# DVE averages the second image, the first pair's projection stands one step sooner, and a pair's values are placed behind the next pair's keys

## The chip, the cores and the metric

One core of one Trainium2 chip. The metric is the device time of one execution in microseconds (us); lower is better. Engines are named as in the profile: PE (TensorE matmuls) and PEld (its weight loads), DVE (VectorE), ACT (ScalarE), POOL (GpSimd), SP (SyncE, which issues DMAs). L245 is line 245 of the kernel before.

## The reference

Eight images of 16 x 16 positions and 128 channels pass through four layers in float32, each image for itself:

- layer 0: group norm over 16 groups, then attention over all 256 positions and a residual;
- layer 1: attention inside rows of 16 positions;
- layer 2: attention over all 256 positions with 16 query and key channels;
- layer 3: multi-head attention with averaged keys and values, which is the layer of this change.

Layer 3, cut to what matters:

```python
qt = conv1x1(x, w_q, b_q).reshape(BS * 8, H * W, -1)           # 8 heads, 16 channels each
xp = avg_pool_3x3_s2_same(x)                                   # 16x16 -> 8x8, divided by the valid count
kt = conv1x1(xp, w_k, b_k).reshape(BS * 8, H * W // 4, -1)
vt = conv1x1(xp, w_v, b_v).reshape(BS * 8, H * W // 4, -1)
attn = softmax(einsum('bnd,bmd->bnm', qt, kt) / 4)
out = conv1x1(einsum('bnm,bmd->bnd', attn, vt).reshape(BS, H, W, -1), w_o, b_o)
return out + x
```

## The kernel before, in words

Channels lie on the 128 partitions; `xT[g]` holds image g as 128 channels by 256 positions and each layer's output is added into it. The work is cut into steps such as ("o", 2, 3), the layer-2 output of image 3. A table gives each step a distance to the step before it, and sorting by start plus image number gives one list, `sequence`. Every engine walks this one list and issues its own share of each step in that order, so a step that stands early in the list stands early on every engine. PSUM banks are handed out round robin in the same order (`place`): a tile waits until the tile eight places ahead of it in the order has been drained.

The steps of layer 3 for image g:

- **pool**: five dependent element-wise operations average `xT[g]` to 8 x 8 into `poolT` (L312 to L321, on POOL; `poolW` is scratch). They wait until DVE has added layer 2's output to `xT[g]` (the "o" step, L511).
- **kv**, once for a pair of images (here pair 0 is images 0 and 1, up to pair 3): PE projects keys and values of the pair (L684, L685), ACT copies the keys to `kT` (L366) and DVE then the values to `vt` (L565).
- **q**: PE projects the queries (L688), ACT copies them (L371).
- On SP, in the kv step: the keys go out to DRAM (`k_rows`, L245), the values too (`v_rows`, L247), and when the keys have landed, eight DMAs read them back into `kdiag` in block-diagonal form (L256), then two DMAs read the values back into `vdiag` (L260). There are two `kdiag` buffers, one per pair in turn; and one `vdiag` per pair. SP does this in order, one thing after the other, and waits on the spot.
- **scores3**: PE needs all eight key DMAs of the pair (L699, 8 matmuls an image), DVE takes the maxima and subtracts them (L518, L520), ACT exponentiates (L408); **share3**: DVE sums and inverts (L527, L530) and POOL scales (L300); **probT3**: PE transposes (L708), ACT copies (L412); **pv**: PE needs the pair's `vdiag` (L720); **x** turns the input back (L730), **y** is the output projection (L737) and DVE adds (L575), after which SP stores.

Before the change kv of pair 0 stands right behind q of image 0, and POOL averages all eight images.

Of the kernel before, what the change touches and what calls it, by code (L numbers as in the profile page):

```python
# [6 lines left out]
IMAGES, SIDE, C = 8, 16, 128  # L7
TOK = SIDE * SIDE
TILES = TOK // 128
# [3 lines left out]
HEADS, DH = 8, 16  # L13
PSIDE = SIDE // 2
# [4 lines left out]
PAIR = 2  # L19
# [5 lines left out]
IMAGES_AT_ONCE = 2  # L25
BIG = float(2 ** 100)
KEY_BUFFERS = 2


def constants():  # L30
# [47 lines left out]
def build(nc, x, packs, out):  # L78
# [7 lines left out]
    with ctx:  # L86
# [3 lines left out]
        def sem(name):  # L90
            return ctx.enter_context(nc.semaphore(name))
# [59 lines left out]
        sequence.insert(sequence.index(("qk", 1, 0)), ("setup", 1, 0))  # L151
        sequence.insert(sequence.index(("qk", 0, 1)), ("group var", 0, HALF))
        sequence.remove(("kv", 3, 0))
        sequence.insert(sequence.index(("q", 3, 0)) + 1, ("kv", 3, 0))


        order = [("xT", 0, 0), ("xT", 0, 2)]
# [27 lines left out]
        def wait_filled(eng, kind, layer, g=0):  # L185

            eng.wait_ge(filled[place[kind, layer, g] % BANKS], count(kind, layer, g))

        def wait_drained(eng, kind, layer, g=0):

            eng.wait_ge(drained[place[kind, layer, g] % BANKS], count(kind, layer, g))

        def view(ap, n):
            return ap.rearrange("p (n f) -> p n f", n=n)
# [8 lines left out]
        s_windows, s_turn = sem("windows_spread"), sem("window_step")  # L203
        s_max, s_inv, s_scaled = (sem(n) for n in ("max_ready", "inv_ready", "prob_scaled"))
        s_pool, s_xb = sem("pool_step"), sem("output_bias_added")
        s_key_rows = sem("key_channels_ready")
        s_keys_out, s_vals_out = ([sem(f"{n}_in_dram{i}") for i in range(IMAGES // PAIR)] for n in ("keys", "values"))
        s_keys, s_vals = ([sem(f"{n}_placed{i}") for i in range(IMAGES // PAIR)] for n in ("keys", "values"))
# [20 lines left out]
        def clear_kdiag(eng, n):  # L229
# [2 lines left out]
            at = n % (QUARTERS // KEY_BUFFERS) * size  # L232
            eng.memset(kdiag[n // (QUARTERS // KEY_BUFFERS)][:, at:at + size, :, :], 0.0).then_inc(s_zero, 1)  # L233

        @block.sync
        def _(sp):
            for g in range(0, IMAGES, 4):
                sp.dma_start(x_all[:, g:g + 2], x_v[:, g:g + 2]).then_inc(s_x[g], 16)
            sp.dma_start(packed[W0][:, :], packs[W0][0]).then_inc(s_packed[W0], 16)
            for step, layer, g in sequence:  # L240
                if step == "kv":
                    i = g // PAIR

                    sp.wait_ge(s_key_rows, i + 1)
                    sp.dma_start(k_dram[i], kT[i][:, :]).then_inc(s_keys_out[i], 16)  # L245
                    wait_drained(sp, "kv", 3, g)
                    sp.dma_start(v_dram[i], vt[i][:, :]).then_inc(s_vals_out[i], 16)  # L247
                    if i == 0:
                        sp.wait_ge(s_zero, QUARTERS + IMAGES // PAIR)
                    if i >= KEY_BUFFERS:  # L250
                        for t in range(TILES):
                            wait_filled(sp, f"scores{t}", 3, PAIR * (i - KEY_BUFFERS) + PAIR - 1)
                    sp.wait_ge(s_keys_out[i], 16)
                    rows = k_dram[i].rearrange("(c e) n -> e c n", e=DH)
                    for c in range(HEADS):
                        sp.dma_start(kdiag[i % KEY_BUFFERS][DH * c:DH * c + DH, c, :, :], rows).then_inc(s_keys[i], 16)  # L256
                    sp.wait_ge(s_vals_out[i], 16)
                    rows = v_dram[i].rearrange("(j m) (c e) -> (m c) j e", m=HEADS, e=DH)
                    for c2 in range(2):
                        sp.dma_start(vdiag[i][KEYS * c2:KEYS * c2 + KEYS, :, c2, :], rows).then_inc(s_vals[i], 16)  # L260
                if step == "y":
                    wait_drained(sp, "y", 3, g)
                    sp.dma_start(out_v[g], y[g][:, :, :]).then_inc(s_y, 16)
            sp.wait_ge(s_y, 16 * IMAGES)

        @block.gpsimd
        def _(pool):
            nc.gpsimd.memset(neg_half[:, :], -0.5).then_inc(s_half, 1)
            pool.wait_ge(s_half, 1)
            for n in range(EARLY, QUARTERS - LATE):  # L270
                clear_kdiag(nc.gpsimd, n)
            for n in range(2):

                wait_drained(pool, "group var", 0, n * HALF)
                at = slice(n * HALF, (n + 1) * HALF)
                nc.gpsimd.tensor_tensor(var_gn[:, at], var_gn[:, at], neg_half[:, :], ALU.pow).then_inc(s_rstd, 1)

            pool.wait_ge(s_packed[W12], 16)
            pool.wait_ge(s_packed[W0], 16)
            for w, gate in (("w1v", "gamma1"), ("w2v", "gamma2")):  # L280
                nc.gpsimd.tensor_scalar(part[w], part[w], part[gate], None, ALU.mult).then_inc(s_gated, 1)
            for late in range(QUARTERS - LATE, QUARTERS):
                clear_kdiag(nc.gpsimd, late)
            for i in range(IMAGES // 2):
                nc.gpsimd.memset(vdiag[i][:, :, :, :], 0.0).then_inc(s_zero, 1)
            for step, layer, g in sequence:
                if step == "turn":

                    pool.wait_ge(s_turn, TURN_STEPS * (g + 1))
                    shape = [128, TILES, STRIPS, STRIP]  # L290
                    nc.gpsimd.tensor_tensor(windows[g].rearrange("p t (s k) -> p t s k", s=STRIPS),  # L291
                                            turned[g][:, :, :].unsqueeze(2).broadcast_to(shape),
                                            part["strip_rows"].unsqueeze(1).unsqueeze(3).broadcast_to(shape), ALU.mult)\
                        .then_inc(s_windows, 1)
                if step == "share3":

                    pool.wait_ge(s_inv3, 2 * (g + 1))
                    for t in range(TILES):
                        p = view(prob[g][:, t, :], HEADS)
                        nc.gpsimd.tensor_tensor(p, p, inv[g][:, t, :].unsqueeze(2).broadcast_to([128, HEADS, KEYS]), ALU.mult)\  # L300
                            .then_inc(s_share3, 1)
                if step == "xb":

                    wait_filled(pool, "scores1", 3, g)
                    nc.gpsimd.tensor_scalar(xb[g], xT[g][:, :], part["bo3"], None, ALU.add).then_inc(s_xb, 1)
                if step == "pool":

                    wait_drained(pool, "o", 2, g)
                    xi = xT[g][:, :].rearrange("p (h w) -> p h w", w=SIDE)
                    w, p = poolW[g], poolT[g // 2][:, g % 2, :, :]  # L310
                    first = g * POOL_STEPS
                    nc.gpsimd.tensor_tensor(w[:, :, :], xi[:, :, 0::2], xi[:, :, 1::2], ALU.add).then_inc(s_pool, 1)  # L312
                    pool.wait_ge(s_pool, first + 1)
                    nc.gpsimd.tensor_tensor(w[:, :, 0:PSIDE - 1], w[:, :, 0:PSIDE - 1], xi[:, :, 2::2], ALU.add)\
                        .then_inc(s_pool, 1)
                    pool.wait_ge(s_pool, first + 2)
                    nc.gpsimd.tensor_tensor(p, w[:, 0::2, :], w[:, 1::2, :], ALU.add).then_inc(s_pool, 1)
                    pool.wait_ge(s_pool, first + 3)
                    nc.gpsimd.tensor_tensor(p[:, 0:PSIDE - 1, :], p[:, 0:PSIDE - 1, :], w[:, 2::2, :], ALU.add).then_inc(s_pool, 1)
                    pool.wait_ge(s_pool, first + 4)  # L320
                    nc.gpsimd.tensor_tensor(p, p, view(inv_count, PSIDE), ALU.mult).then_inc(s_pool, 1)  # L321

        @block.scalar
        def _(act):
# [97 lines left out]
        def _(dve):  # L422
# [124 lines left out]
            for step, layer, g in sequence:  # L547
# [12 lines left out]
                if step == "kv":  # L560
                    if g == 0:
                        dve.wait_ge(s_packed[W3], 16)
                    wait_filled(dve, "kv", 3, g)
                    dve.wait_ge(s_key_rows, g // PAIR + 1)
                    nc.vector.tensor_tensor(vt[g // PAIR][:, :], psum("kv", 3, g)[:, PAIR * PTOK:PAIR * PTOK + C], part["bv3"], ALU.add)\  # L565
                        .then_inc(*drained_by("kv", 3, g))
                if step == "scores3":
                    for t in range(TILES):
                        scores3(g, t)
# [9 lines left out]
        def _(pe):  # L579
# [99 lines left out]

            def keys_values3(g):  # L680

                pe.wait_ge(s_pool, (g + 2) * POOL_STEPS)
                ps, pooled = begin("kv", 3, g), poolT[g // PAIR][:, :, :, :].rearrange("p i h w -> p (i h w)")
                mm(ps[:, 0:PAIR * PTOK], part["w3k"], pooled, start=True, stop=True)  # L684
                mm(ps[:, PAIR * PTOK:PAIR * PTOK + C], pooled, part["w3v"], start=True, stop=True).then_inc(*filled_by("kv", 3, g))  # L685
# [161 lines left out]
```

## Time and profile before

| what | before |
|---|---|
| three runs, us | 138.91, 139.18, 140.83 (median 139.18) |
| the profiled execution | 138.04 |
| its span, first to last instruction | 136.2 |
| mean granted TensorE clock | 0.997 |
| PE, DVE, ACT, POOL busy | 121.5, 91.3, 76.1, 59.7 |

The profiled execution takes 1.8 us more than its span (138.04 against 136.2). Times inside the profile count from the span's start. Busy shares are averages over stages with different limits, so the table alone does not tell what a stage waits for; the chain of waits and the timeline of each engine do.

### The profile page before, as it was taken

To read this page: it belongs to the slowest core of one execution; us is meant where nothing else is said; L and a number is where in the kernel's file an instruction comes from. 1 tells how busy PE (TensorE), PEld (TensorE's weight loads), DVE (VectorE), ACT (ScalarE), POOL (GpSimd) and SP (SyncE) were. 2 spreads that over 40 slices of the span, in tenths; PEclk is the share of its full clock that TensorE was granted. 3 is DMA by queue.
4 is the path that set the end of the run, shared out by engine and by line. 5 is a ranking of instruction groups with operands and counts; after the bars stand their busy time and mean duration, and the time that the engine had idled before them with its cause. 6 is when DMAs were issued, how large, how long until landed. Compare 5 with 4: busy or idle time off the path is not lost.

```text
span 136.2 us, 3586 instructions
## 1 busy us (share of the span) xinstructions
PE 121.5 (89%) x1391; PEld 90.1 (66%) x1391; DVE 91.3 (67%) x212; ACT 76.1 (56%) x226; POOL 59.7 (44%) x88
## 2 busy tenths in 40 slices
PE   6785999999999999999989993958959999989990
PEld 4464999997776677767668892413315676878990
DVE  5776696999532554588978622669699999950072
ACT  0435445599956548558796752143516476597420
POOL 8941992000000131321038888702365666889400
PEclk9999999999999999999999999999999999999998
DMA  3950000000000000000000024445463500000046
GB/s 94 329 162 0 0 5 2 0 2 0 0 0 5 0 5 0 0 5 0 0 0 0 25 78 112 90 128 82 135 99 116 82 0 5 5 0 5 5 118 190
DMA packets 19104, 6.41 MB, mean 47 GB/s; under 512 B 9360, under 2 KB 18960, under 8 KB 19088
## 3 DMA queue, kind: packets, MB, share of 16 engines
q1 hardware_dynamic: 17456, 4.92, 15.2%
q10 hardware_dynamic: 1632, 1.27, 3.2%
q8 instruction: 11, 0.18, 0.6%
q14 instruction: 5, 0.04, 0.1%
HBM read 4.61 MB, written 1.57 MB: 45 GB/s over the span
## 4 chain that ended last, share of the span: by engine, by line
PE 54%; DVE 32%; DMA 4%; issue 3%; ACT 3%; POOL 1%; ACTq 0%; DVEq 0%
PE bank L677 11%; DVE prob L520 8%; PE bank L622 8%; DVE negmax L518 7%; DVE inv L527 5%; PE bank L720 4%; DMA x_all<-in_x_dram 4%; DVE prob L491 4%; PE bank L661 3%; PE bank L674 3%; PE bank L615 3%; PE bank L737 3%; DVE negmax L482 3%; PE bank L607 3%; PE bank L608 3%
## 5 line engine op out<-in xcount | busy, mean ns | idle before, releaser
L360 ACT ACTIVATE prob<-bank,negmax 128x256 f32<-128x256 f32 (+1 forms) x48 | 19.4, 414 | 16.8 <-DVE negmax L482 16.6
L300 POOL TENSOR_TENSOR prob<-prob,inv 128x512 f32<-128x512 f32 x16 | 16.3, 1042 | 15.5 <-DVE inv L530 15.5
L408 ACT ACTIVATE prob<-prob 128x512 f32<-128x512 f32 x16 | 10.1, 631 | 19.3 <-DVE prob L520 19.3
L699 PE MATMUL bank<-kdiag,qT 128*32 128x512 f32 x128 | 15.4, 597 | 5.9 <-issue 5.9
L291 POOL TENSOR_TENSOR probT<-turned,packed 128x256 f32<-128x256 f32 x8 | 4.9, 612 | 35.5 <-DVE turned L502 35.5
L677 PE MATMUL bank<-probT,v 128*128 128x256 f32 x64 | 16.9, 387 | 0.4 <-issue 0.4
L508 DVE SCALAR_TENSOR_TENSOR xT<-bank,packed,xT 128x256 f32<-128x256 f32 x16 | 7.6, 483 | 13.0 <-PE bank L677 8.3
L622 PE MATMUL bank<-packed,xT 128*128 128x128 f32 x96 | 15.6, 287 | 0.2 <-ACT prob L360 0.2
L622 PEld LDWEIGHTS bank<-packed,xT 128*128 128x128 f32 x96 | 13.2, 191 | 2.1 <-issue 1.2
L677 PEld LDWEIGHTS bank<-probT,v 128*128 128x128 f32 x64 | 11.1, 190 | 3.1 <-issue 2.2
L720 PEld LDWEIGHTS bank<-probT,vdiag 128*32 128x32 f32 x512 | 11.4, 112 | 2.6 <-issue 2.6
L482 DVE TENSOR_REDUCE negmax<-bank 128x2 f32<-128x512 f32 (+1 forms) x24 | 12.5, 522 | 0.3 <-PE bank L651 0.3
L518 DVE TENSOR_REDUCE negmax<-bank 128x8 f32<-128x512 f32 x16 | 10.6, 661 | 3.2 <-PE bank L699 3.2
L720 PE MATMUL bank<-probT,vdiag 128*32 128x32 f32 x512 | 12.0, 199 | 0.3 <-ACT probT L412 0.3
L699 PEld LDWEIGHTS bank<-kdiag,qT 128*32 128x32 f32 x128 | 3.7, 109 | 12.6 <-issue 12.6
L491 DVE TENSOR_TENSOR prob<-prob,inv 128x512 f32<-128x512 f32 x16 | 11.5, 720 | 0.6
L520 DVE TENSOR_TENSOR prob<-bank,negmax 128x512 f32<-128x512 f32 x16 | 11.1, 691 | 0.6
L233 POOL MEMSET kdiag<- 128x4096 f32 x3 | 10.5, 3512 | 0.1
L395 ACT ACTIVATE probT<-bank 128x512 f32<-128x512 f32 x16 | 9.2, 634 | 1.6 <-PE bank L661 1.6
L360 ACT ACTIVATION_READ_ACCUMULATOR prob<-bank,negmax 128x1 f32 x48 | 9.8, 205 | 0.0
L661 PE MATMUL bank<-packed,prob 128*128 128x128 f32 x64 | 9.6, 275 | 0.2 <-DVE prob L491 0.2
L527 DVE TENSOR_REDUCE inv<-prob 128x16 f32<-128x1024 f32 x8 | 9.6, 1202 | 0.0
(90 smaller groups left out, 233.4 us busy)
## 6 DMA issues: line engine op xcount, KB each, us to landing
kdiag<-k_rows SPq DMA_DIRECT2D x32, 64.0 KB, 2.4
out_dram<-x_all SPq DMA_DIRECT2D x8, 128.0 KB, 2.0
x_all<-in_x_dram SPq DMA_DIRECT2D x2, 256.0 KB, 4.1
x_all<-in_x_dram ACTq DMA_DIRECT2D x2, 256.0 KB, 5.5
vdiag<-v_rows SPq DMA_DIRECT2D x8, 64.0 KB, 2.9
packed<-in_pack_dram ACTq DMA_DIRECT2D x1, 321.0 KB, 5.8
k_rows<-kT SPq DMA_DIRECT2D x4, 64.0 KB, 2.3
v_rows<-vt SPq DMA_DIRECT2D x4, 64.0 KB, 1.9
```

Of the source, the lines that this page charges most:

```text
L300: nc.gpsimd.tensor_tensor(p, p, inv[g][:, t, :].unsqueeze(2).broadcast_to([128, HEADS, KEYS]), ALU.mult)\
L360: last = nc.scalar.activation(prob[g][:, t, 0:keys], psum("scores", layer, g)[:, keys * t:keys * t + keys], ACT.Exp, bias=negmax[g][:, t, ...
L482: nc.vector.tensor_reduce(out=negmax[g][:, :, 0], in_=view(psum("scores", layer, g)[:, 0:TILES * keys_of(layer)], TILES), op=ALU.max, axis ...
L491: nc.vector.tensor_tensor(p, p, inv[g][:, :, 0:1].broadcast_to([128, TILES, TOK]), ALU.mult).then_inc(s_scaled, 1)
L518: nc.vector.tensor_reduce(out=negmax[g][:, t, :], in_=s3, op=ALU.max, axis=AX.X, negate=True).then_inc(s_max3, 1)
L520: nc.vector.tensor_tensor(view(prob[g][:, t, :], HEADS), s3, negmax[g][:, t, :].unsqueeze(2).broadcast_to([128, HEADS, KEYS]), ALU.add)\
L527: nc.vector.tensor_reduce(out=inv[g][:, :, :], in_=prob[g][:, :, :].rearrange("p t (c m) -> p t c m", c=HEADS), op=ALU.add, axis=AX.X).the ...
L622: last = mm(ps[:, C * t:C * t + C], xT[g][:, 128 * t:128 * t + 128], part[f"w{layer}v"], start=True, stop=True)
L661: last = transpose(ps[:, TOK * k + 128 * t:TOK * k + 128 * t + 128], prob[g][:, t, 128 * k:128 * k + 128], ident)
L677: last = mm(ps[:, 0:TOK], vals[:, k, :], probT[g][:, 0, TOK * k:TOK * k + TOK], start=k == 0, stop=k == TILES - 1)
L699: last = mm(ps[STRIP * s:STRIP * s + STRIP, :].rearrange("p (c m k) -> p c k m", c=HEADS, m=HKEY), qT[g][:, 0, HTOK * j:HTOK * j + HTOK], ...
L720: last = mm(ps[STRIP * p:STRIP * p + STRIP, at:at + HTOK], vdiag[g // 2][:, HEADS * (g % 2) + j, :, :].rearrange("p c e -> p (c e)"), prob ...
```

## The change

Three edits:

1. `POOLED_BY_DVE = 1`: image 1's five averaging operations are issued by DVE, with their own semaphore; POOL keeps the other seven images. The pool step of image 1 keeps its place in the list, so on DVE it stands behind the maxima of layer 2's image 7 and ahead of the update of `xT[2]`. The five operations now stand in a helper, `average`.
2. kv of pair 0 moves ahead of ("o", 2, 3). Before, ("o", 2, 3), ("probT", 2, 5) and ("q", 3, 0) stood between.
3. On SP the values are no longer placed with their pair's keys. `place_keys(i)` is followed by `place_values(i - 1)`; the last pair's values follow at the end. Within `place_values` the write to DRAM and the read back stand together.

```diff
+POOLED_BY_DVE = 1
...
         sequence.remove(("kv", 3, 0))
-        sequence.insert(sequence.index(("q", 3, 0)) + 1, ("kv", 3, 0))
+        sequence.insert(sequence.index(("o", 2, 3)), ("kv", 3, 0))
...
+        def average(eng, ops, g, step, first):
+
+            xi = xT[g][:, :].rearrange("p (h w) -> p h w", w=SIDE)
+            w, p = poolW[g], poolT[g // 2][:, g % 2, :, :]
+            ops.tensor_tensor(w[:, :, :], xi[:, :, 0::2], xi[:, :, 1::2], ALU.add).then_inc(step, 1)
+            eng.wait_ge(step, first + 1)
...
+            ops.tensor_tensor(p, p, view(inv_count, PSIDE), ALU.mult).then_inc(step, 1)
...
+            def place_keys(i):
+
+                sp.wait_ge(s_key_rows, i + 1)
+                sp.dma_start(k_dram[i], kT[i][:, :]).then_inc(s_keys_out[i], 16)
...
+                sp.wait_ge(s_keys_out[i], 16)
+                rows = k_dram[i].rearrange("(c e) n -> e c n", e=DH)
+                for c in range(HEADS):
+                    sp.dma_start(kdiag[i % KEY_BUFFERS][DH * c:DH * c + DH, c, :, :], rows).then_inc(s_keys[i], 16)
+
+            def place_values(i):
+
+                wait_drained(sp, "kv", 3, PAIR * i)
+                sp.dma_start(v_dram[i], vt[i][:, :]).then_inc(s_vals_out[i], 16)
+                sp.wait_ge(s_vals_out[i], 16)
+                rows = v_dram[i].rearrange("(j m) (c e) -> (m c) j e", m=HEADS, e=DH)
+                for c2 in range(2):
+                    sp.dma_start(vdiag[i][KEYS * c2:KEYS * c2 + KEYS, :, c2, :], rows).then_inc(s_vals[i], 16)
...
-                    sp.wait_ge(s_key_rows, i + 1)
-                    sp.dma_start(k_dram[i], kT[i][:, :]).then_inc(s_keys_out[i], 16)
-                    wait_drained(sp, "kv", 3, g)
-                    sp.dma_start(v_dram[i], vt[i][:, :]).then_inc(s_vals_out[i], 16)
...
+                    place_keys(i)
+                    if i > 0:
+                        place_values(i - 1)
+                    if i == IMAGES // PAIR - 1:
+                        place_values(i)
...
-                if step == "pool":
-
+                if step == "pool" and g != POOLED_BY_DVE:
                     wait_drained(pool, "o", 2, g)
...
+                    average(pool, nc.gpsimd, g, s_pool, (g - (g > POOLED_BY_DVE)) * POOL_STEPS)
...
+                if step == "pool" and g == POOLED_BY_DVE:
+                    wait_drained(dve, "o", 2, g)
+                    average(dve, nc.vector, g, s_pool_dve, 0)
...
-                pe.wait_ge(s_pool, (g + 2) * POOL_STEPS)
+                if g == 0:
+                    pe.wait_ge(s_pool_dve, POOL_STEPS)
+                pe.wait_ge(s_pool, (g + 1) * POOL_STEPS)
```

How the three edits move instructions, on the three engines that the prediction speaks of. On SP, the DMAs of layer 3 before; the numbers behind the names count pairs (of `kdiag`, the two buffers):

```order
L245 DMA k_rows0<-kT0 128x128
L247 DMA v_rows0<-vt0 128x128
L256 DMA kdiag0<-k_rows0 16x8x128 x8
L260 DMA vdiag0<-v_rows0 64x16x16 x2
L245 DMA k_rows1<-kT1 128x128
```

and now:

```order
L259 DMA k_rows1<-kT1 128x128
L268 DMA kdiag1<-k_rows1 16x8x128 x8
L273 DMA v_rows0<-vt0 128x128
L277 DMA vdiag0<-v_rows0 64x16x16 x2
L259 DMA k_rows2<-kT2 128x128
L268 DMA kdiag0<-k_rows2 16x8x128 x8
L273 DMA v_rows1<-vt1 128x128
L277 DMA vdiag1<-v_rows1 64x16x16 x2
L259 DMA k_rows3<-kT3 128x128
L268 DMA kdiag1<-k_rows3 16x8x128 x8
```

The write of the values has moved from the place between the keys' write and the keys' read back to a place behind the next pair's key reads.

On PE around kv of pair 0 before (the numbers are those of the banks and images):

```order
L661 MATMUL bank7<-packed0,prob4 128x128 x4
L677 MATMUL bank0<-probT3,v3 128x256 x2
L661 MATMUL bank1<-packed0,prob5 128x128 x4
L688 MATMUL bank2<-xT0,packed4 128x256
L684 MATMUL bank3<-poolT0,packed4 128x128
L685 MATMUL bank3<-packed4,poolT0 128x128
```

and now:

```order
L677 MATMUL bank7<-packed0,prob4 128x128 x4
L702 MATMUL bank0<-poolT0,packed4 128x128
L703 MATMUL bank0<-packed4,poolT0 128x128
L693 MATMUL bank1<-probT3,v3 128x256 x2
L677 MATMUL bank2<-packed0,prob5 128x128 x4
L706 MATMUL bank3<-xT0,packed4 128x256
```

Three steps of PE (the output of image 3, the transposes of image 5, the queries of image 0) now stand behind the projection that needs the averages.

On DVE around image 1's averaging now (before, the same rows without the L241 to L249 ones, and `vt0` behind `prob7`):

```order
L495 TENSOR_REDUCE negmax7<-bank3 128x2
L241 TENSOR_TENSOR prob1<-xT1 128x128
L243 TENSOR_TENSOR prob1<-prob1,xT1 128x16x7
L245 TENSOR_TENSOR poolT0<-prob1 128x64
L247 TENSOR_TENSOR poolT0<-poolT0,prob1 128x56
L249 TENSOR_TENSOR poolT0<-poolT0,packed0 128x64
L524 TENSOR_TENSOR xT2<-bank6,xT2 128x256
L501 RECIPROCAL inv6<-total6 128x2
L504 TENSOR_TENSOR prob6<-prob6,inv6 128x2x256
L578 TENSOR_TENSOR vt0<-bank0,packed4 128x128
L524 TENSOR_TENSOR xT3<-bank1,xT3 128x256
```

The five operations stand ahead of the update of `xT2`, for which POOL's averaging of image 2 waits.

## Rows read from the trace of the kernel before

**Rows 1.** The page's second part, granted TensorE clock in 40 slices of the span

```profile
PEclk9999999999999999999999999999999999999998
```

**Rows 2.** Chain that ended last: start us, us, what; the waits and the tail

```profile
83.01 2.08 issue
...
118.29 0.63 ACT prob L408
...
120.10 1.49 PE bank L720 x64
121.58 1.02 PE bank L708 x8
122.61 0.22 PE bank L730 x2
```

**Rows 3.** The same chain, around kv of pair 0 on PE

```profile
74.06 0.86 PE bank L677 x4
...
75.36 0.43 PE bank L688 x2
...
75.82 0.46 PE bank L684 x2
```

**Rows 4.** Timeline of DVE: start, us, engine, line, operation, out<-in; layer 2's last steps

```profile
72.69 0.16 DVE L488 RECIPROCAL inv<-total 128x2 f32<-128x2 f32 x1
72.89 0.92 DVE L491 TENSOR_TENSOR prob<-prob,inv 128x512 f32<-128x512 f32 x1
73.73 0.68 DVE L482 TENSOR_REDUCE negmax<-bank 128x2 f32<-128x512 f32 x1
```

**Rows 5.** Timeline of POOL: first and last operation of image 1's averaging

```profile
72.86 0.40 POOL L312 TENSOR_TENSOR prob<-xT 128x128 f32<-128x128 f32 x1
...
74.97 0.75 POOL L321 TENSOR_TENSOR poolT<-poolT,packed 128x64 f32<-128x64 f32 x1
```

**Rows 6.** Lines 491 and 500 on DVE: duration ns min/median/max, first and last start

```profile
L491 DVE TENSOR_TENSOR prob<-prob,inv x16: 691/693/917, 24.8 to 76.0; 128x512 f32<-128x512 f32 x16
...
L500 DVE TENSOR_TENSOR prob<-prob,inv x8: 224/225/226, 44.8 to 60.6; 128x64 f32<-128x64 f32 x8
```

**Rows 7.** Timeline of ACT: the keys' copies of pairs 0 and 1

```profile
76.67 0.39 ACT L366 ACTIVATE kT<-bank,packed 128x128 f32<-128x128 f32 x1
...
81.32 0.37 ACT L366 ACTIVATE kT<-bank,packed 128x128 f32<-128x128 f32 x1 [0.78 <-PE bank L685]
```

**Rows 8.** Timeline of SP's DMA issues in layer 3; a row merges what follows directly

```profile
77.08 0.34 SPq L245 DMA_DIRECT2D k_rows<-kT  x1
...
79.43 3.71 SPq L256 DMA_DIRECT2D kdiag<-k_rows  x8
...
83.18 1.35 SPq L260 DMA_DIRECT2D vdiag<-v_rows  x2
84.58 0.66 SPq L245 DMA_DIRECT2D k_rows<-kT  x1
...
92.02 0.66 SPq L245 DMA_DIRECT2D k_rows<-kT  x1
...
99.59 0.67 SPq L245 DMA_DIRECT2D k_rows<-kT  x1
```

**Rows 9.** Line 247, the values' write to DRAM (4 DMAs): issue to landing

```profile
DMA to landing us min/median/max: 1.6/1.9/3.5
```

**Rows 10.** Timeline of PE in layer 3

```profile
100.29 1.92 PE L699 MATMUL bank<-kdiag,qT 128*32 128x512 f32 x16 [1.84 <-issue]
...
107.39 1.92 PE L699 MATMUL bank<-kdiag,qT 128*32 128x512 f32 x16
...
117.90 1.14 PE L708 MATMUL bank<-packed,prob 128*128 128x128 f32 x8
119.34 0.41 PE L730 MATMUL bank<-packed,qT 128*128 128x128 f32 x2 [0.31 <-ACT x_all L416]
```

**Rows 11.** Line 245, the keys' write to DRAM (4 DMAs): issue to landing

```profile
DMA to landing us min/median/max: 2.2/2.3/2.4
```

More of the change, by code:

```diff
@@ L205, in build @@
         s_pool, s_xb = sem("pool_step"), sem("output_bias_added")
+        s_pool_dve = sem("pool_step_by_vector")
         s_key_rows = sem("key_channels_ready")
@@ L233, in clear_kdiag @@
             eng.memset(kdiag[n // (QUARTERS // KEY_BUFFERS)][:, at:at + size, :, :], 0.0).then_inc(s_zero, 1)
+        def average(eng, ops, g, step, first):
[3 more added lines that the diff above has]
+            eng.wait_ge(step, first + 1)
+            ops.tensor_tensor(w[:, :, 0:PSIDE - 1], w[:, :, 0:PSIDE - 1], xi[:, :, 2::2], ALU.add).then_inc(step, 1)
+            eng.wait_ge(step, first + 2)
+            ops.tensor_tensor(p, w[:, 0::2, :], w[:, 1::2, :], ALU.add).then_inc(step, 1)
+            eng.wait_ge(step, first + 3)
+            ops.tensor_tensor(p[:, 0:PSIDE - 1, :], p[:, 0:PSIDE - 1, :], w[:, 2::2, :], ALU.add).then_inc(step, 1)
+            eng.wait_ge(step, first + 4)
+            ops.tensor_tensor(p, p, view(inv_count, PSIDE), ALU.mult).then_inc(step, 1)
         @block.sync
@@ L239, in _ @@
             sp.dma_start(packed[W0][:, :], packs[W0][0]).then_inc(s_packed[W0], 16)
+            def place_keys(i):
+                sp.wait_ge(s_key_rows, i + 1)
+                sp.dma_start(k_dram[i], kT[i][:, :]).then_inc(s_keys_out[i], 16)
+                if i == 0:
+                    sp.wait_ge(s_zero, QUARTERS + IMAGES // PAIR)
+                if i >= KEY_BUFFERS:
+                    for t in range(TILES):
+                        wait_filled(sp, f"scores{t}", 3, PAIR * (i - KEY_BUFFERS) + PAIR - 1)
+                sp.wait_ge(s_keys_out[i], 16)
[9 more added lines that the diff above has]
+                    sp.dma_start(vdiag[i][KEYS * c2:KEYS * c2 + KEYS, :, c2, :], rows).then_inc(s_vals[i], 16)
             for step, layer, g in sequence:
@@ L242, in _ @@
                     i = g // PAIR
-                    sp.wait_ge(s_key_rows, i + 1)
-                    sp.dma_start(k_dram[i], kT[i][:, :]).then_inc(s_keys_out[i], 16)
-                    wait_drained(sp, "kv", 3, g)
-                    sp.dma_start(v_dram[i], vt[i][:, :]).then_inc(s_vals_out[i], 16)
[L248 to L260, printed above, removed]
+                    place_keys(i)
[3 more added lines that the diff above has]
+                        place_values(i)
                 if step == "y":
@@ L305, in _ @@
                     nc.gpsimd.tensor_scalar(xb[g], xT[g][:, :], part["bo3"], None, ALU.add).then_inc(s_xb, 1)
-                if step == "pool":
+                if step == "pool" and g != POOLED_BY_DVE:
                     wait_drained(pool, "o", 2, g)
[L309 to L321, printed above, removed]
+                    average(pool, nc.gpsimd, g, s_pool, (g - (g > POOLED_BY_DVE)) * POOL_STEPS)
         @block.scalar
```

## The prediction

> **What bounds the kernel now.** I read four views in this order: the clock row of the page, the chain of waits, the timelines of PE, DVE and POOL at 72 to 78 us where kv of pair 0 falls due, and the timeline of SP from there on. The clock is full throughout [rows 1], so PE's times can be added up. In the chain, look at the wait at 83.01: PE has projected its fifth image's queries, the next step is the first image's scores, and for 2.08 us it has nothing to do until the keys of pair 0 are in place at 85.09 [rows 2]. From there DVE carries the chain to 118.3, ACT hands over, and from 120.10 on PE alone carries it to the end, 13 us of queued matmuls [rows 2]. In the timeline of SP see that it never rests from 77.08 to the last pair: the keys' write, their landing, eight reads back, two reads of values, and at once the next pair's write at 84.58, 92.02 and 99.59 [rows 8]. The keys of pair 1 were ready at 81.32 + 0.37 = 81.69 [rows 7] and waited 2.9 us for SP. So SP is a second bound, and it hides well only because PE can wait: before the scores of image 4 PE stands still for 1.84 us until 100.29 [rows 10], which is 8.27 us after that pair's write was issued, as 85.09 is 8.01 us after 77.08. The scores of image 6 begin at 107.39 without a wait, 7.80 us after 99.59: just in time. From 107.39 to 120.10 PE is busy but for little: the eight transposes at 117.90 took 1.44 us to the next row where the tail does eight in 1.02, and the two at 119.34 took 0.76 where the tail does them in 0.22 [rows 2, 10]. PE's whole slack behind the scores of image 6 is thus 0.42 + 0.54 = 0.96 us.
>
> **Edit 1, DVE averages image 1.** The trace has no such operation on DVE. The nearest rows with SBUF inputs are 64 columns in 0.225 us and 512 in 0.69 [rows 6], a slope of 1.04 ns a column: 128, 112, 64, 56 and 64 columns give 0.29 + 0.27 + 0.225 + 0.22 + 0.225 = 1.23. A dependent operation starts 0.04 after the end of the one ahead (72.69 + 0.16 to 72.89 [rows 4]), so with five such gaps 1.4 us. Bounds: five times the 0.16 of a tiny operation and the gaps, 1.0; and no slower than POOL did it, up to 75.72 from 72.86, 2.9 [rows 5]. I take 1.4, since the widths are inside those of the rows. DVE gets there behind the maxima of image 7. Before, DVE's scaling at 72.89 took 0.92 beside POOL, where 0.69 is the rule [rows 4, 6]. POOL now idles there, since image 2 is not updated yet, so the maxima end at about 74.18 instead of 74.41, and the averages are ready at 74.1 + 1.4 = 75.5. Before, POOL had them at 74.97 + 0.75 = 75.72 [rows 5]. **The two engines do not work side by side**: POOL had done image 0 by 72.86, before DVE begins. The gain is 0.2 us. What is queued behind on DVE is the update of image 2, 256 columns and so between the 0.225 and the 0.69 of the rows; for its end at about 75.95 waits POOL's image 2, which before began right behind 75.72. POOL's seven images therefore end when eight did; its cover is the same as before, and I cost it at nothing.
>
> **Edit 2, kv of pair 0 earlier.** PE is free for it at 74.06 and now waits for the averages until 75.6, about 1.55 us idle, where before it did 75.79 - 74.06 = 1.73 us of other work [rows 3]. That work moves behind. kv starts at 75.62 instead of 75.82. The keys' copy on ACT follows at once at 76.3 instead of 76.67 [rows 7], because two transposed copies and a query copy no longer stand ahead: 0.36 sooner. PE has 1.73 us more between kv and the scores: it gets there at 83.01 - 0.20 + 1.73 = 84.54. The keys of pair 0 land at 85.09 - 0.36 = 84.73. So the scores start 0.36 us sooner, and the wait of 2.08 us has become one of 1.55 at the averages and 0.2 at the scores. Nothing else is gained there.
>
> **Edit 3, SP's order.** Keys of pair 0: SP is busy from 76.72 to 82.8 (as 77.08 to 83.14 [rows 8], 6.06). Pair 1's projection stands 1.73 - 0.20 = 1.53 later on PE, so its keys are ready at 81.69 + 1.53 = 83.22 [rows 7] and are written at 83.25, sooner than 84.58. They land 8.0 later at 91.25, 1.3 sooner than before; nobody gains, because DVE then has image 1 in hand. Then the values of pair 0. Before, their write cost SP nothing, since it stood in the keys' round trip, and only the two reads counted, 1.35 [rows 8]. Now SP waits for its landing: the four writes took 1.6 to 3.5, median 1.9 [rows 9], and the keys' write, the only one that goes out behind reads still under way as the values' now does, 2.2 to 2.4 [rows 11]. I take 2.2 for the nearest case: a values step of 2.2 + 1.35 = 3.55. Bounds are 1.6 + 1.35 = 2.95 and 3.5 + 1.35 = 4.85. The order by which the keys skip one values step is thus paid back twice over:
>
> - pair 2 is written at 83.25 + 6.1 + 3.55 = 92.9 (before 92.02) and lands at 100.9 (100.29);
> - pair 3 is written at 92.9 + 6.1 + 3.55 = 102.55 (before 99.59) and lands at 110.55 (107.39).
>
> The Trainium skill, "DMA: Bandwidth & Descriptors", section "Queues, rings and completion order", says that a DMA's semaphore increment lands only after every earlier write of the same DMA engine. By that rule the values' write, behind the last key read, could not be seen at the lowest row's value, and with the low bound gone the sum could not come out near the lower end of this case; the trace shows no values' write in that place.
>
> **The sum.** PE meets the scores of image 6 at 100.9 + (107.39 - 100.29) = 108.0 and waits for the keys until 110.55, 2.5 us. Against before it starts them 110.55 - 107.39 = 3.16 later. The slack of 0.96 takes up part, and the tail at 120.10 starts 2.2 us later. DVE's last maxima need scores that come at 110.55 + 1.1 instead of being ready ahead, so it slips by 0.1 to 0.3 and does not decide. The tail's 13 us are unchanged. Gains of 0.36 at the first scores do not add: the waits behind them are SP's. The span is 136.2 + 2.2 = 138.4 and the profiled execution's own time 138.04 + 2.2 = 140.2. That execution was 1.1 us under the median of the runs, so in medians 139.18 + 2.2 = **141.4**, 1.6% above. Two per cent, 2.8 us, is about what a measurement of this kernel can tell from no change.
>
> **Rivals.**
> A. The round trip is short and PE never waits for pair 3; then the 0.36 at the first scores carries through: 139.18 - 0.36 = 138.8, a little faster. For this pair 3 must land by 107.39 + 0.96 - 0.36 = 108.0, 2.55 sooner than I have it, so the two values steps together cost at most 7.1 - 2.55 = 4.55 us, each 2.3, of which 1.35 is issuing: a write seen after 0.95 us. Against it speaks that none of four was seen before 1.6. It would also come true if SP's queue were not in order, which the rows exclude, or if PE had more slack than 0.96. Halfway to it, with writes of 1.6, pair 3 lands at 109.35 and the result is +1.0, 140.2.
> B. A values' write takes 3.5 us once, as one of four did [rows 9]. Pair 3 lands 1.3 later still: +3.5, 142.7, slower by 2.5%. It decides from a mean write of 2.5 on (+2.8). One of the two that count being so slow is what makes this likely; against it, that write stood beside a keys' write.
> C. The averaging on DVE takes 2.2 us or more, because strided inputs are slower there than broadcast ones. Every later start on SP moves by the same 0.8: +3.0, 142.2. For it: nothing in the rows is strided.
> D. PE's clock. The two longest waits in layer 3 were about 2 us and the clock stayed at its full level [rows 1, 2, 10]; the new one is 2.5. If it fell to the lower of its two levels behind that wait, the 1.9 us of scores there would take up to 3.8, and the result be +4.1, 143.3. The Trainium skill, "TensorE: Matmul & The Clock Gate", section "HAM oscillation — how this bites in real kernels", describes such a fall behind a wait for a DMA as a cost that comes back with each wait; the trace with its waits of 2 us shows none.
>
> **Chances and range.** Forecast (140.2 to 142.0) 0.58; A, with all that ends under 140.2, 0.20; B 0.13; C 0.06; D 0.03. The range from 139.2 to 142.7 holds the forecast, the upper part of A and most of B and C. Faster by over 2% would need 2.8 us, more than the first wait of 2.08 in full, 0.02. Within 2% 0.75, slower by over 2% 0.23 (B, C, D and a little noise).
>
> **What will show it.** Right, step by step: five DVE operations of 0.2 to 0.3 us ending at about 75.5; a PE wait of about 1.5 us ahead of the first kv and almost none ahead of the first scores, which begin at 84.7; SP writing keys at 76.7, 83.3, 92.9 and 102.6; 2.2 us between a values' write and its first read; a PE wait of about 2.5 us ahead of the scores of image 6, and PE without a gap from there to its end. Wrong: if PE starts image 6's scores by 108, if the values' write is seen in about 1 us, or if PE waits again behind image 6's scores for DVE or ACT, so that its slack was larger than 0.96.

## The result and the profile after

The changed kernel took 141.22 us in the median of 20 runs (139.76 to 143.48), the kernel before 139.19 beside it (138.44 to 141.93). The ratio is 1.0145, 95% interval 1.0124 to 1.0166: slower by 2.0 us, where 2.2 were forecast. Here and in the table of experiments a median is of all runs of a kernel and a ratio only of those within 1.5% of its fastest, so the two need not agree, least of all for edit 3 alone, where that leaves three runs of six. The profiled execution has a span of 139.7 us and a mean clock of 0.959, against 136.2 and 0.997. Not all of those 3.5 us belong to the change: the two traces part before any changed instruction. The projection of pair 0 comes at 77.22, 1.60 later than my 75.62, and the first query copy of layer 0 stands at 16.67 in one trace and 15.52 in the other. From the first keys' write to the end of the span it is 59.1 us before (136.2 - 77.08) and 61.3 now (139.7 - 78.40).

The clock row of the page after, in 40 slices, which answers to [rows 1]:

```profile
PEclk9997799999999999999999999999955999999998
```

It has two hollows of two slices each: one in layer 0 ahead of the change (10 to 17 us), one in layer 3 (101 to 108 us). The chain of waits after, the pieces that answer to [rows 2, 3]:

```profile
75.72 1.50 issue
77.22 0.46 PE bank L702 x2
...
86.15 0.07 issue
86.21 1.92 PE bank L717 x16
...
98.28 3.79 issue
102.08 3.64 PE bank L717 x16
105.72 1.90 PE bank L726 x8
107.62 2.00 PE bank L717 x16
...
111.95 1.85 PE bank L717 x16
```

Read it downward. The wait of 2.08 us ahead of the first scores is gone (0.07), one of 1.50 stands ahead of kv of pair 0, and then comes a new one of 3.79 us ahead of the scores of image 4, where before there were 1.84 [rows 10]. Behind it the same 16 score matmuls take 3.64 us instead of 1.92 and eight transposes 1.90 instead of 1.02. The scores of image 6 follow at 111.95 with no wait. The stretches of that place (the first two overlap), with the busy times of PE, PEld, DVE, ACT and POOL, the granted clock, the DMA share and GB/s:

```profile
98.00:102.00 4.00, 0.28 (x3) 0.04 (x1) 2.91 (x7) 1.25 (x3) 1.15 (x2) 0.88 0.43 117
100.00:104.00 4.00, 1.92 (x12) 0.68 (x16) 3.90 (x7) 1.23 (x3) 2.04 (x2) 0.63 0.26 58
104.00:108.00 4.00, 4.00 (x22) 1.77 (x16) 3.90 (x7) 2.23 (x6) 2.95 (x3) 0.51 0.48 88
108.00:112.00 4.00, 4.00 (x92) 2.70 (x88) 3.85 (x7) 2.03 (x5) 2.95 (x3) 1.00 0.38 105
```

PE does 0.28 us of work in the first, is granted 0.51 in the third, which is the lower level of 1.2 GHz, and all of 2.4 GHz again in the fourth.

This fall is not what most executions had. Between 100 and 108 us it takes 4 x 0.37 + 4 x 0.49 = 3.4 us of full clock, 0.025 of the span, so an execution with the whole of it cannot have a mean clock above 0.975. Of the 20 runs 15 had a mean of 0.984 to 0.988, and their median is 141.16, still 2.0 us above the kernel before. The loss is there without the long fall.

SP's issues after, which answer to [rows 8]:

```profile
78.40 0.34 SPq L259 DMA_DIRECT2D k_rows<-kT  x1
80.55 3.65 SPq L268 DMA_DIRECT2D kdiag<-k_rows  x8
84.85 0.34 SPq L259 DMA_DIRECT2D k_rows<-kT  x1
86.61 3.62 SPq L268 DMA_DIRECT2D kdiag<-k_rows  x8
90.27 0.43 SPq L273 DMA_DIRECT2D v_rows<-vt  x1
92.41 1.35 SPq L277 DMA_DIRECT2D vdiag<-v_rows  x2
93.80 1.08 SPq L259 DMA_DIRECT2D k_rows<-kT  x1
96.16 3.65 SPq L268 DMA_DIRECT2D kdiag<-k_rows  x8
99.85 0.43 SPq L273 DMA_DIRECT2D v_rows<-vt  x1
102.18 1.30 SPq L277 DMA_DIRECT2D vdiag<-v_rows  x2
103.53 0.66 SPq L259 DMA_DIRECT2D k_rows<-kT  x1
105.85 3.65 SPq L268 DMA_DIRECT2D kdiag<-k_rows  x8
```

A values step takes 93.80 - 90.27 = 3.53 us and 103.53 - 99.85 = 3.68. The keys of pair 3 are written 25.1 us after those of pair 0, before 22.5. The landing of the four values' writes, which answers to [rows 9]:

```profile
DMA to landing us min/median/max: 2.1/2.3/2.3
```

And image 1's averaging on DVE:

```profile
75.76 0.28 DVE L241 TENSOR_TENSOR prob<-xT 128x128 f32<-128x128 f32 x1
76.08 0.28 DVE L243 TENSOR_TENSOR prob<-prob,xT 128x112 f32<-128x112 f32 x1
76.39 0.22 DVE L245 TENSOR_TENSOR poolT<-prob 128x64 f32<-128x64 f32 x1
76.65 0.22 DVE L247 TENSOR_TENSOR poolT<-poolT,prob 128x56 f32<-128x56 f32 x1
76.90 0.23 DVE L249 TENSOR_TENSOR poolT<-poolT,packed 128x64 f32<-128x64 f32 x1
```

### The profile page after: what moved, and what is told of

Its sections match the earlier page's. It is cut to its first block, busy times and chain, and to the rows that moved or that the text cites. A ratio compares the mean times of both kernels' runs of the same rounds, so it can differ in the third digit from the quotient of the medians.

```text
span 139.7 us, 3587 instructions
## 1 busy us (share of the span) xinstructions
PE 125.5 (90%) x1391; PEld 92.3 (66%) x1391; DVE 93.3 (67%) x217; ACT 76.7 (55%) x226; POOL 57.5 (41%) x83
## 4 chain that ended last, share of the span: by engine, by line
PE 77%; DVE 10%; issue 5%; DMA 4%; POOL 1%; ACT 1%; ACTq 0%; DVEq 0%
PE bank L717 12%; PE bank L693 11%; PE bank L738 8%; PE bank L638 8%; PE bank L726 7%; DMA x_all<-in_x_dram 4%; DVE prob L504 3%; PE bank L677 3%; PE bank L623 3%; PE bank L690 3%; PE bank L631 3%; PE bank L624 3%; PE bank L755 3%; PE bank L706 3%; DVE negmax L495 3%
## 5 line engine op out<-in xcount | busy, mean ns | idle before, releaser
L717 PE MATMUL bank<-kdiag,qT 128*32 128x512 f32 x128 | 17.2, 660 | 4.4 <-issue 4.4
L591 DVE TENSOR_TENSOR x_all<-bank,x_all 128x256 f32<-128x256 f32 x8 | 3.4, 425 | 10.9 <-PE bank L755 10.8
L354 ACT ACTIVATE v<-bank 128x256 f32<-128x256 f32 x24 | 9.1, 382 | 1.3 <-PE bank L638 1.3
```

What stands on the lines that cost most here:

```text
L717: last = mm(ps[STRIP * s:STRIP * s + STRIP, :].rearrange("p (c m k) -> p c k m", c=HEADS, m=HKEY), qT[g][:, 0, HTOK * j:HTOK * j + HTOK], ...
```

## The experiments

The lateness of the keys and the fall of the clock are two explanations that one trace can't separate. The expectations call them "late keys" and "clock". "Warm" in the table stands for extra matmuls that PE does in a wait to keep its clock up. Every ratio is to the kernel before, run beside it.

| kernel | median, us | ratio | 95% interval |
|---|---|---|---|
| edit 3 alone | 143.70 | 1.021 | 1.0122 to 1.0297 |
| edits 1 and 2 | 138.15 | 0.9914 | 0.9875 to 0.9952 |
| the same again | 138.70 | 0.995 | 0.9908 to 0.9992 |
| changed, write in the keys' round trip | 138.26 | 0.9942 | 0.9904 to 0.9979 |
| changed, warm at image 4 | 142.93 | 1.0248 | 1.0191 to 1.0305 |
| changed, warm at images 4 and 6 | 142.22 | 1.0181 | 1.0129 to 1.0232 |
| before, warm in its waits | 141.30 | 1.0105 | 1.0052 to 1.0157 |
| edit 1 alone | 139.20 | 0.9957 | 0.9922 to 0.9991 |
| edits 1 and 2, warm in the waits | 139.01 | 0.9972 | 0.9932 to 1.0011 |
| changed, values issued by ACT | 138.32 | 0.993 | 0.9893 to 0.9968 |
| edit 2 alone | 139.97 | 1.0016 | 0.9977 to 1.0055 |

**Edit 3 alone.** The kernel before with SP's part of the change:

```diff
...
+                    place_keys(i)
+                    if i > 0:
+                        place_values(i - 1)
...
```

> The kernel before with edit 3 alone (values placed behind the next pair's keys). Late keys (my theory: each values step makes SP wait a full write, 3.5 us instead of 1.35, so that the keys of pairs 2 and 3 land later): nearly the whole loss is here, about +1.5 to +2.2 us against before, ratio 1.011 to 1.016; keys of pair 3 land 2.4 to 3 us later than in before. Clock (rival: the keys are hardly later, but the one longer PE wait before the scores of image 4 lets TensorE fall to its lower level, and that costs the time): also slower, but the profile shows a granted clock of 0.5 to 0.7 behind that wait; without such a fall the ratio stays under 1.005. Edits 1 and 2 (second rival: they cause the loss): ratio 1.00.

Measured 1.021. The whole loss is here; whether it is more than the change lost is not shown, since the interval (1.0122 to 1.0297) holds 1.0145 and the six runs spread from 141.26 to 145.59 us. Its profile has both things at once and so decides nothing between them: the keys of pair 3 are written 26.3 us after those of pair 0 (104.98 - 78.70; 22.5 before), and behind a wait of 3.90 us the scores of image 4 take 3.19.

**Edits 1 and 2 alone**, SP as before:

```diff
+POOLED_BY_DVE = 1
...
+        sequence.insert(sequence.index(("o", 2, 3)), ("kv", 3, 0))
```

> Edits 1 and 2 alone (DVE averages image 1, kv of pair 0 one step sooner), SP's order as before. Late keys: everything of layer 3 starts 0.2 to 0.4 us sooner and nothing is late, ratio 0.997 to 1.000. Clock: the same, the PE waits of layer 3 are 1.5 us or shorter and the clock stays at 1.0. Edits 1 and 2 as the cause: ratio 1.01.

Measured 0.9914, lower than any case expected. The scores in its timeline on PE:

```profile
84.88 1.92 PE L707 MATMUL bank<-kdiag,qT 128*32 128x512 f32 x16 [0.52 <-issue]
...
92.39 1.92 PE L707 MATMUL bank<-kdiag,qT 128*32 128x512 f32 x16 [2.02 <-issue]
...
100.04 1.92 PE L707 MATMUL bank<-kdiag,qT 128*32 128x512 f32 x16 [1.78 <-issue]
...
107.10 1.92 PE L707 MATMUL bank<-kdiag,qT 128*32 128x512 f32 x16
```

The first scores start 0.21 sooner than the 85.09 of before and those of image 6 0.29 sooner, without a wait. Two waits are longer than the 1.5 us expected, and the clock stays full behind them. Edits 1 and 2 cost nothing.

**The write in the keys' round trip.** The changed kernel, where the values' write moves up and SP waits once a pair:

```diff
                 sp.dma_start(k_dram[i], kT[i][:, :]).then_inc(s_keys_out[i], 16)
+                if i > 0:
+                    write_values(i - 1)
...
```

> The changed kernel, but a pair's values are written to DRAM between the next keys' write and its landing, so SP waits for one landing a pair and not two; the reads of the values still stand behind the next pair's keys. Late keys: keys of pair 2 land 1.5 us sooner than in before and those of pair 3 about 1 us sooner, the loss goes and 0.3 to 0.5 us are won against before, ratio 0.996 to 0.999. Clock: PE's longest wait in layer 3 is then under 2 us, no fall, the same ratio. If the ratio stays near 1.0145 the write's round trip is not the cause.

Measured 0.9942, with nothing changed but where the write stands. SP in it:

```profile
83.95 0.34 SPq L259 DMA_DIRECT2D k_rows<-kT  x1
84.33 0.43 SPq L275 DMA_DIRECT2D v_rows<-vt  x1
86.10 3.63 SPq L270 DMA_DIRECT2D kdiag<-k_rows  x8
89.78 1.35 SPq L284 DMA_DIRECT2D vdiag<-v_rows  x2
91.17 0.66 SPq L259 DMA_DIRECT2D k_rows<-kT  x1
```

Between the keys' last read and the next keys' write lie the 1.35 us of the reads, not 3.5, and the keys of pair 3 are written 21.4 us after those of pair 0 (98.87 - 77.50), where it was 22.5 before and 25.1 in the changed kernel. The order "values behind the next keys" is harmless; the second wait for a landing is the loss.

**The clock held at image 4.** The changed kernel, with bf16 matmuls on the `warm_up` tile, as PE does them at its start, in the wait:

```diff
+WARM = 30
...
+                if (g, t) == (4, 0):
+                    for _ in range(WARM):
+                        mm(ps[:, 0:TOK], warm_up[:, 0:128], warm_up[:, :], start=True, stop=True)
                 pe.wait_ge(s_keys[i], 16 * HEADS)
```

> The changed kernel with 30 bf16 matmuls of 128 x 256 on PE ahead of the scores of image 4, while PE waits there for the keys of pair 2 (3.79 us in the profile of the changed kernel); they go to the bank that the scores overwrite. Clock: TensorE stays at its full level behind the wait and the scores and transposes there take 1.9 and 1.0 us again instead of 3.6 and 1.9; if that is the whole cause, the 2.0 us come back, ratio to before 1.000. Late keys: the clock stays full too, but then PE waits for the keys of pair 3 (about 1.6 us ahead of the scores of image 6) and only some 0.4 to 0.5 us come back, ratio 1.010 to 1.012.

Measured 1.0248, slower than the changed kernel and not faster as both theories had it. Its timeline on PE shows why: the wait moved to image 6.

```profile
97.27 3.44 PE L716 MATMUL bank<-warm_up 128*128 128x256 bf16 x30
101.30 1.92 PE L721 MATMUL bank<-kdiag,qT 128*32 128x512 f32 x16 [0.60 <-DMA kdiag<-k_rows]
...
111.70 3.21 PE L721 MATMUL bank<-kdiag,qT 128*32 128x512 f32 x16 [3.27 <-DMA kdiag<-k_rows]
```

Image 4's scores take 1.92 us again, so the fall was what had made them 3.64. But PE now stands 3.27 us ahead of image 6, the very wait of the prediction, and the clock falls behind that one, where nothing covers it: from those scores to the end of the span it is 29.4 us, against 27.8 in the changed kernel (139.7 - 111.95). In the changed kernel PE's slow 5 us had lain in the time in which it would have waited for the keys of pair 3 anyway.

**The clock held at both places**, 30 and 18 such matmuls:

```diff
+WARM = {4: 30, 6: 18}
...
+                for _ in range(WARM.get(g, 0) if t == 0 else 0):
+                    mm(ps[:, 0:TOK], warm_up[:, 0:128], warm_up[:, :], start=True, stop=True)
```

> The changed kernel with warm-up matmuls in both long waits: 30 ahead of the scores of image 4 and 18 ahead of those of image 6. The clock then stays full in layer 3. Late keys as the root: PE still waits for the keys of pair 3 and the loss without any fall of the clock is what I had summed, +1.5 to +2.2 us, ratio 1.010 to 1.016, and at least 0.8 per cent better than with the first wait alone kept warm (1.0248). Clock as the root: with the level kept at both places nothing of the loss is left, ratio 1.000 to 1.004.

Measured 1.0181, so the loss is there at full clock. Clock row of its page, and PE at image 6:

```profile
PEclk9999999999999999999999999999999999999999
```

```profile
107.91 2.13 PE L715 MATMUL bank<-warm_up 128*128 128x256 bf16 x18
...
111.23 1.92 PE L720 MATMUL bank<-kdiag,qT 128*32 128x512 f32 x16 [1.19 <-DMA kdiag<-k_rows]
```

PE is there at 107.91 and gets the keys at 111.23. In this execution SP's eight reads for pair 3 took 4.52 us instead of 3.65, so 0.9 of the 3.3 are chance and 2.4 the wait that was forecast as 2.5. Not all of the 1.0181 belongs to the schedule: this kernel takes 2.6 to 3.0 us more than its span, where the others take 1.8 to 2.1. By the spans, 139.2 against 137.4 beside it in the medians of the runs compared, it loses 1.8 us at full clock.

**The same matmuls in the kernel before**, in its three waits of about 2 us:

```diff
+WARM = {0: 15, 2: 14, 4: 12}
```

> The kernel before with warm-up matmuls in its three waits of about 2 us (15, 14 and 12 ahead of the scores of images 0, 2 and 4). If falls of the clock behind such waits are what makes executions of before differ by 3 us and put its median 1.2 us over its fastest, the ratio is 0.990 to 0.995 and the spread smaller. If not, 1.000 to 1.003 (the warm-up matmuls may run over by a little).

Measured 1.0105: my guess that falls of the clock behind those waits keep the median of before 1.2 us over its fastest run is not borne out. The clock was full in the profile, and yet the time longer. It is true that executions of the kernel before with a mean clock under 0.98 were long, 19 of the 86 run beside the experiments, with a median near 141.2 against 139.4 for the rest. But holding the clock did not bring the time down, so the two may have a common cause. What stands out in the profile is one DMA issue of SP:

```profile
90.45 1.76 SPq L257 DMA_DIRECT2D kdiag<-k_rows  x1
```

The median of this line in the kernel before is 0.431 us. **Edits 1 and 2 with the same matmuls** at images 2 and 4:

> Edits 1 and 2 with SP's order as before, and warm-up matmuls in the two waits that are left in layer 3 (14 ahead of the scores of image 2, 12 ahead of those of image 4). If the clock also falls now and then behind these, 0.2 to 0.6 us below edits 1 and 2 alone, ratio to before 0.987 to 0.990; if not, 0.991 to 0.993.

Measured 0.9972, no gain on 0.9914 and 0.995. Work put into a wait did not pay in any of four kernels. Why is open. What the profiles show is that all four have a block of eight key reads that takes 4.5 to 5.0 us, which three of the other ten have as well.

**Edit 1 alone:**

> Edit 1 alone: DVE averages image 1, kv of pair 0 and SP's order as before. The averages are ready 0.2 us sooner and PE has its three steps to do meanwhile, so the wait of about 2 us ahead of the first scores remains. Clock falls behind long waits as the source of the gain of edits 1 and 2 together: no gain here, ratio 0.998 to 1.000. The sooner keys as its source: the same 0.2 to 0.4 us, and then the gain of both edits (0.9914) stays unexplained. If the averaging on DVE itself is the gain (POOL relieved), ratio 0.992.

Measured 0.9957 (0.9922 to 0.9991), between the cases; its profile keeps a wait of 1.86 us ahead of the first scores.

**Edit 2 alone:**

> Edit 2 alone: kv of pair 0 ahead of the output of image 3, POOL averages all eight images, SP's order as before. PE waits about 1.7 us for the averages and then only 0.5 us for the first keys instead of 2.08. If the gain of edits 1 and 2 (0.9914) comes from the wait ahead of the first scores being short (fewer falls of the clock behind it), most of it is here: 0.992 to 0.995. If it comes from the sooner averages, this edit gives 0.999 to 1.000.

Measured 1.0016, so the short wait is not the source of the gain. **Edits 1 and 2 again**, because the parts did not make up the whole:

> Edits 1 and 2 with SP's order as before, a second time, since edit 1 alone gave 0.9957 and edit 2 alone 1.0016 while both together had given 0.9914. If both together do more than the two apart, 0.990 to 0.994 again. If the first measurement was low by chance, 0.995 to 0.999, which is the product of the two apart and my working of 0.36 us.

Measured 0.995, in between again. Both measurements hold 0.9908 to 0.9952 in common, 0.7 to 1.3 us, where I had worked out 0.36 (0.9974). Its profile has the clock fall behind a wait of 1.91 us ahead of image 2's scores, which take 2.87 us, and still its span is 136.1 as in the first one with 1.92. So a fall can cost nothing where something else is the bound behind it, as DVE is here, while the one ahead of image 6 above went with 1.6 us more. The two measurements together do not settle whether both edits win more than edit 1 alone, whose interval overlaps both.

**The values issued by ACT**, SP left with the keys:

```diff
+            def write_values(i):
+                wait_drained(act, "kv", 3, PAIR * i)
+                act.dma_start(v_dram[i], vt[i][:, :]).then_inc(s_vals_out[i], 16)
...
```

> The changed kernel with the values' DMAs issued by ACT: a pair's write at the next kv step, its two reads at the start of a later scores step, so that SP has the keys alone. Late keys: the keys of pairs 2 and 3 are then written as soon as they are ready (about 89.5 and 97.5), land at about 97.6 and 105.5, PE never waits 2 us in layer 3, ratio 0.987 to 0.992, if ACT bears its 12 issues of about 0.5 us. Rival: ACT is on the path (its exponentials wait behind the issues), every image of the layer is 0.3 us longer, ratio 1.00 to 1.01. Clock: no fall in the profile in either case.

Measured 0.993. SP now waits for keys instead of keys for SP, and the loss is gone by a second way, but no more is won than with edits 1 and 2: from the first scores on DVE carries the chain of waits. PE still waits 1.89 and 1.86 us ahead of images 2 and 4, against my expectation, since SP's reads took 3.9 and 4.8 us.

**The changed kernel's profile again:**

> One more profile of the changed kernel, nothing edited. Late keys with a clock that falls by chance behind the long wait: keys of pair 2 land 23 to 25 us after the first keys' write again and those of pair 3 33 to 35 us after it; PE waits 3 us or more ahead of the scores of image 4; behind that the clock is either full (then PE waits a second time, ahead of image 6) or at half (then it does not), and the span from the first keys' write to the end is the same within 1 us in both.

One run, 142.31 us, span 140.4:

```profile
102.91 3.64 PE L717 MATMUL bank<-kdiag,qT 128*32 128x512 f32 x16 [3.90 <-issue]
...
112.57 1.92 PE L717 MATMUL bank<-kdiag,qT 128*32 128x512 f32 x16
```

The same wait, the same fall, and 61.2 us from the first keys' write at 79.19 to the end, as in the first profile (61.3). The case of a full clock behind that wait did not occur in either.

## Why the prediction was right, and where not

- **Edit 1** held: 75.76 to 77.13, 1.37 us (1.4), each operation within 0.02 of its estimate from the slope. (The prediction's 75.5 is a rounding low: 74.18 + 1.4 is 75.6.) Rival C, 2.2 us or more, did not come. It did not run beside POOL, which waited 3.14 us for the update of image 2.
- **Edit 2** held: a wait of 1.50 (1.55), 8.99 us from kv to the first scores (84.73 - 75.62 = 9.11).
- **The values step** held: 3.53 and 3.68 (3.55). The landing of 2.2, taken from the keys' write and not from the values' own median of 1.9, was measured as 2.1 to 2.3. The reason given for it, reads still under way ahead of the write, is weaker than it was put: pair 0's keys' write before had no read ahead of it and also took 2.3. No write on the path took 3.5 us, so B did not come; one of 3.6 in the second profile stood behind the last pair's key reads, where no keys wait for SP. The rule of the Trainium skill, "DMA: Bandwidth & Descriptors", section "Queues, rings and completion order", that a semaphore increment lands only after the earlier writes of its DMA engine, fits: in the profiles with this order no write right behind key reads was seen before 1.9, and the low bound of 1.6 did not occur.
- **The keys' step** was sized 0.7 too long for pair 1: 90.27 - 84.85 = 5.42 us instead of 6.1, because the keys' write now goes out without a values' write beside it and was followed by the reads after 1.76. So pair 3 is written 25.1 us after pair 0 and not 25.8.
- **PE's wait** failed in its place. I had carried the wait of 1.84 ahead of image 4 over from before and let only image 6 wait for 2.5. But the keys of pair 1 came sooner and PE used them, against "nobody gains": counted from the first keys' write, the scores of image 2 started after 13.9 us and not 15.5, and PE was done with everything ahead of image 4 after 19.9 and not 21.4, at 98.28, and stood there 3.79 us. The second step that failed is "PE meets the scores of image 6 at 100.9 + 7.1": the 7.1 us of work took 9.9 (102.08 to 111.95), behind a fall to the half clock. Rival D, to which I had given 0.03 and +4.1 us, did happen as an event, but behind image 4's wait and not image 6's. There its price does not apply, since the slow stretch and the wait for pair 3 lie over each other: PE reached image 6 at 111.88, and the last key read, issued at about 109.1 with 2.4 to land, was there at 111.5. So the fall cost 0.4 us at most in this profile. Behind image 6's wait, as D had it, the fall came in the kernel kept warm at image 4: 1.0248 is +3.5 us. With the clock held at both places the ratio is 1.0181, so the fall is not what makes the loss.
- **The slack** of 0.96 held: from the scores of image 6 to the tail 11.8 us (111.88 to 123.72), as 12.71 - 0.96 = 11.75.
- **The sum** for layer 3 was +2.2. The profiles show 61.3 and 61.2 against 59.1 from the first keys' write, 2.1 to 2.2 more, and since that write stands 0.36 sooner now, 1.8 net. The runs say 2.0. That the number came so close is in part luck: in the profile the keys of pair 3 were there 0.7 us sooner than forecast and PE, slowed by the fall, used them 0.4 late. The 0.36 is my estimate and not a measurement; in the two profiles of edits 1 and 2 the first keys' write stood 0.47 and 0.57 us sooner than before. The remaining 1.7 us of the profiled span lie in layers 0 to 2 and differ from execution to execution of one kernel: kv of pair 0 came at 77.22 in one profile of the changed kernel and at 78.01 in the other.

That the keys' lateness is the root is shown by two kernels that take it away by different means (0.9942, 0.993), and that it is not the clock by one that holds the clock (1.0181). The 15 runs of the changed kernel without the long fall have the whole 2.0 us, so it adds little to the median; where those runs lost what clock they lost is not on record. Whether edits 1 and 2 together really win about 1 us rather than 0.36, and why, stays open.

## What to carry to other kernels

When a DMA pair "write, wait, read back" moves in an in-order queue, ask what its wait was hidden under: here the write of the values cost nothing in the round trip of the keys and 2.2 us of SP by itself, twice on the path. A queue that waits on the spot is an engine like another: add up its loop, here 7.5 us a pair before ((99.59 - 77.08) / 3) and 9.0 to 9.7 now, against the 8.0 us in which DVE uses up a pair (the maxima of image 4 start at 103.57 and those of image 6 at 111.58 before). And a transfer that comes sooner in one place can lengthen the wait in the next, so after each shift recompute who arrives first.

## What was not expected of the hardware

- TensorE fell to its lower level behind a wait of 3.8 to 3.9 us in both profiles of the changed kernel and in that of edit 3 alone, behind 3.27 in one experiment, and behind waits of 1.91 to 2.23 in three (1.99 and 2.01 in edit 3 alone, 2.23 in edit 2 alone, 1.91 in edits 1 and 2 again), but not behind 2.08 and 2.00 us in the kernel before or 2.02 in edits 1 and 2. So about 2 us of rest went either way.
- One DMA issue on SP of about 0.43 us now and then takes far longer, up to 1.76 above. Eight reads of the keys took 4.5 to 5.0 us instead of 3.65 at least once in seven of the twelve experiments' profiles (the longest single read issue in them 0.96 to 1.76 us), which moves the keys by about 1 us. In the two profiles of the changed kernel no read was long, but the issue of pair 2's keys' write took 1.08 and 1.34 us.
